# A gated Mamba block and a mixture of experts on one core: epsilon's add on GpSimd, fewer products of zeros, C*h and weight pieces dealt out anew

### Which function is being tuned?

```python
# x (4, 256, 256), ctx (4, 256, 128); 16 states, 256 channels; 8 experts, 2 per token, F = 128
z = layernorm(x)
xi = in_proj_w @ ctx;  u = silu(causal_conv4(xi) + conv_b)
dt_lo, Bm, Cm = split(x_proj_w @ u)
delta = softplus(dt_proj_w @ dt_lo + dt_proj_b);  A = -exp(A_log)
for t in range(256):
    state = state * exp(delta[t] * A) + (delta[t] * u[t]) * Bm[t]
    y[t] = sum_n(state * Cm[t])
y = (y + D * u) * silu(z)
x = x + tanh(g_xattn) * y

h = layernorm(x)                      # (x - mean) / sqrt(var + 1e-5)
w = top-2 softmax weights of h @ router_w, scaled to sum 1
x = x + tanh(g_ffn) * sum_e w[e] * ((silu(h @ gate[e]) * (h @ up[e])) @ down[e])
```

### What does the change do?

Epsilon is added on GpSimd, from a column filled at the start, ahead of the inverse deviation of each sequence. The zeros' products go from 16 to 6 at the second place of body 1 and from 16 to 3 ahead of the tail. One quarter of the third sequence's downs is issued ahead of the last two states' turns instead of two. C*h of states 4 and 6 of body 0, and of states 8 to 10 of the later bodies, is on VectorE; others go to GpSimd. Two of the high pieces and two more of the low ones move from body 0 to body 1.

```diff
-    FCHAIN = 12
-    FVAR = 5
+    FCHAIN = 11
+    FVAR = 4
     ON_DVE = [
-        [n for n in range(NS) if n not in (4, 6)],
-        [1, 4, 7, 10, 13, 15],
-        [1, 4, 7, 10, 13, 15],
-        [1, 4, 7, 10, 13, 15],
+        list(range(NS)),
+        [1, 3, 5, 8, 9, 10, 12, 15],
+        [1, 4, 8, 9, 10, 15],
+        [1, 4, 8, 9, 10, 15],
     ]
-    HIGH_AT = {4: (0,), 5: (1,), 8: (2, 3), 9: (4,), 10: (5,), 13: (6,), 14: (7,)}
-    LOW_AT = [10, 11, 12, 13, 14, 15]
+    HIGH_AT = {4: (0,), 8: (1, 2), 9: (3,), 14: (4,), 15: (5,)}
+    LOW_AT = [10, 11, 12, 13]
+    LOW_THEN = [0, 1, 2, 4]
...
+            gp.memset(eps[:, :], EPS).then_inc(eps_ready, 1)
+            gp.wait_ge(eps_ready, 1)
...
             def inv_std(b):
                 gp.wait_ge(fchain, FCHAIN * b + FVAR)
+                gp.tensor_tensor(fve[:, :], fmv[:, :, 1], eps[:, :].to_broadcast([P, TC]), ALU.add).then_inc(fve_ready, 1)
+                gp.wait_ge(fve_ready, b + 1)
                 gp.tensor_tensor(frs[:, :], fve[:, :], minus_half.to_broadcast([P, TC]), ALU.pow).then_inc(frs_ready, 1)
...
-                    if b == 1 and n < PIECES - len(LOW_AT):
-                        low_weights(len(LOW_AT) + n)
+                    if b == 1 and n in LOW_THEN:
+                        low_weights(len(LOW_AT) + LOW_THEN.index(n))
...
+                    if b == 1 and n < 2:
+                        high_weights(6 + n)
...
                     dve.bn_aggr(fmv[:, t, :], fst[:, t, :]).then_inc(fchain, 1)
-                dve.wait_ge(fchain, k + 2 * TC)
-                dve.tensor_scalar(fve[:, :], fmv[:, :, 1], EPS, None, ALU.add).then_inc(fchain, 1)
...
                     if b == 1 and n == 4:
-                        keep_warm(wb[2], 16)
+                        keep_warm(wb[2], 6)
...
                     if b == B - 1 and n == 15:
                         turn_hidden(b - 1, 2)
                         downs_of(b - 1, 0)
-                        downs_of(b - 1, 1)
...
             turn_hidden(last_b - 1, 3)
-            for q in (2, 3):
+            for q in (1, 2, 3):
                 downs_of(last_b - 1, q)
-            keep_warm(dab[2], 16)
+            keep_warm(dab[2], 3)
```

More of the change, by code:

```diff
@@ L162, in mamba_moe_program @@
         fve = sb("fve", [P, TC])
+        eps = sb("eps", [P, 1])
         frs = sb("frs", [P, TC])
@@ L207, in mamba_moe_program @@
         gs_ready, hid_ready, hidt_ready = sem("gs_ready"), sem("hid_ready"), sem("hidt_ready")
-        fshift_ready = sem("fshift_ready")
+        fve_ready, fshift_ready, eps_ready = sem("fve_ready"), sem("fshift_ready"), sem("eps_ready")
         tail_full, sc_done = sem("tail_full"), sem("sc_done")
```

### Where does the old version spend its time?

One profiled execution on the slowest core, in us unless ns is written; L12 is line 12 of the kernel. 1 busy time (PEld: TensorE's weight loads), 2 busy tenths in 40 slices (PEclk: granted clock), 3 DMA queues, 4 the chain that ended last, 5 costly groups with the idle time before them and its releaser, 6 DMA issues.

```text
span 202.6 us, 2925 instructions
## 1 busy us (share of the span) xinstructions
PE 165.2 (82%) x986; PEld 140.4 (69%) x986; DVE 153.0 (76%) x280; ACT 119.8 (59%) x242; POOL 140.8 (70%) x129
## 2 busy tenths in 40 slices
PE   8479998826258995998689689868986999989994
PEld 8349966715157974887578478657865888978883
DVE  0588979777999679599999959999995994355310
ACT  3369599999922626957563596664639741242320
POOL 0165899999999966999999799999979520200000
PEclk9999999765858999999999999999999999999999
DMA  5907998499413205131304900000100000100001
GB/s 149 318 18 181 408 424 351 193 427 419 163 53 105 104 0 210 73 134 55 157 0 126 340 0 5 0 0 0 48 9 0 0 0 3 52 0 0 0 8 47
DMA packets 6798, 23.20 MB, mean 114 GB/s; under 512 B 1144, under 2 KB 4096, under 8 KB 4736
## 3 DMA queue, kind: packets, MB, share of 16 engines
q1 hardware_dynamic: 5168, 21.69, 28.7%
q10 hardware_dynamic: 1616, 1.33, 2.1%
HBM read 21.84 MB, written 1.18 MB: 114 GB/s over the span
## 4 chain that ended last, share of the span: by engine, by line
PE 36%; DVE 18%; ACT 14%; DMA 10%; issue 10%; POOL 8%; SPq 2%; DVEq 0%; POOLq 0%
DMA raw_gs<-in_w_gate_up 6%; DVE conv_h L645 6%; PE wb L1019 5%; ACT dab L463 5%; PE wb L958 5%; PE wb L960 4%; PE wb L959 4%; POOL dbu L350 4%; DVE hps L645 4%; PE yb L906 4%; DMA conv_h<-in_conv_w_t 3%; POOL ch L360 3%; ACT L558 2%; DVE raw_gs L768 2%; PE wb L1048 2%
## 5 line engine op out<-in xcount | busy, mean ns | idle before, releaser
L350 POOL TENSOR_TENSOR dbu<-du,b_rows 128x512 f32<-128x512 f32 x62 | 78.4, 1280 | 2.7 <-DMA b_rows<-bc_hbm 2.4
L463 ACT ACTIVATE dab<-delta,a_neg 128x255 f32<-128x255 f32 x128 | 54.4, 464 | 39.9 <-DVE conv_h L645 28.5
L360 POOL TENSOR_TENSOR ch<-conv_h,c_rows 128x512 f32<-128x512 f32 x32 | 41.0, 1282 | 11.7 <-DVE conv_h L645 11.7
L906 PE MATMUL yb<-consts_sb,ch 128*128 128x128 f32 x256 | 40.8, 298 | 8.0 <-DVE ch L666 6.2
L906 PEld LDWEIGHTS yb<-consts_sb,ch 128*128 128x128 f32 x256 | 33.9, 154 | 14.4 <-DVE ch L666 7.9
L645 DVE TENSOR_TENSOR_SCAN conv_h<-dab,dbu 128x512 f32<-128x512 f32 x34 | 41.0, 1214 | 2.0 <-ACT dab L463 0.9
L645 DVE TENSOR_TENSOR_SCAN hps<-dab,dbu 128x512 f32<-128x512 f32 x30 | 36.6, 1219 | 3.8 <-ACT dab L463 3.0
L958 PE MATMUL wb<-whi,ctx_hi 128*128 128x512 f32 x56 | 24.1, 430 | 7.5 <-ACT raw_gs L509 5.1
L1019 PE MATMUL wb<-down_sb,raw_gs 128*128 128x256 f32 x112 | 26.3, 380 | 0.0
L768 DVE SCALAR_TENSOR_TENSOR raw_gs<-raw_gs,wt,wb 128x128 f32<-128x128 f32 x56 | 15.5, 339 | 11.0 <-PE wb L960 11.0
L1019 PEld LDWEIGHTS wb<-down_sb,raw_gs 128*128 128x128 f32 x112 | 20.3, 190 | 2.5 <-DVE raw_gs L768 0.3
(11 more groups left out here) (144 smaller groups left out, 245.9 us busy)
## 6 DMA issues: line engine op xcount, KB each, us to landing
b_rows<-bc_hbm SPq DMA_DIRECT2D x7, 1024.0 KB, 5.4
c_rows<-bc_hbm SPq DMA_DIRECT2D x7, 1024.0 KB, 5.0
raw_gs<-in_w_gate_up SPq DMA_DIRECT2D x1, 2048.0 KB, 13.1
x_sb<-in_x ACTq DMA_DIRECT2D x1, 1024.0 KB, 8.8
down_sb<-in_w_down SPq DMA_DIRECT2D x1, 1024.0 KB, 17.0
out<-x_sb SPq DMA_DIRECT2D x3, 256.0 KB, 2.4
conv_h<-in_conv_w_t SPq DMA_DIRECT2D x1, 512.0 KB, 5.8
b_rows<-bc_hbm SPq DMA_DIRECT2D x1, 512.0 KB, 6.3
```

The costliest lines, as they stand in the source:

```text
L350: gp.tensor_tensor(halves(dbu[:, g % RING, :]), du[:, b % 2, :, :], row_of(b_rows, b, n), ALU.mult)\
L360: gp.tensor_tensor(ch[:, g % CHR, :, :], halves(h[:, pool_before(b, n) % HR, :]), row_of(c_rows, b, n), ALU.mult).then_inc(chp_ready, 1)
L463: last = act.activation(dst[:, c, 1:L], delta[:, b, c, 1:L], ACT.Exp, scale=a_neg[:, c, n:n + 1])
L906: return pe.matmul(yb[:, o:o + P], src[:, c, t * P:(t + 1) * P], ident, start=False, stop=stop, is_transpose=True)
```

### How long did it take before?

| what | value |
|---|---|
| median of 3 runs | 204.58 us (204.38 to 205.56) |
| the profiled execution's own time | 204.4 us |
| its span | 202.6 us |
| TensorE busy (matmul) | 165.2 us, 82% |
| VectorE busy | 153.0 us, 76% |
| GpSimd busy | 140.8 us, 70% |
| ScalarE busy | 119.8 us, 59% |
| mean granted clock of TensorE | 0.948 |

### Faster or slower?

| what | before | after |
|---|---|---|
| median | 204.77 us (204.38 to 205.56, 4 runs) | 195.62 us (195.29 to 196.14, 4 runs) |
| the profiled execution's own time | 204.4 us | 195.29 us |
| its span | 202.6 us | 193.5 us |

The account below looks back on a forecast made before the run. VectorE and GpSimd were taken to share the scans' path between a ScalarE-paced first body and a TensorE-paced tail. 5.5 + 0.7 + 1.0 + 2.9 = 10.1 us, from 204.6 to about 194.5 us, range 190.5 to 199.

Parts of the forecast that it names:

- Epsilon: Body 1: VectorE's 4.06 us add is held until GpSimd idles; on GpSimd some 0.2 us, next scan 3.9 us earlier.
- Two low pieces and two products of C and h fewer in body 0 let GpSimd reach it earlier: Body 0: less GpSimd work lets it reach body 1's epsilon add earlier; no size of its own given.
- Body 1's zeros: Body 1: 20 passes of zeros fewer give back about 2.3 us of VectorE's 2.35 us idle for the scores.
- The tail: End: a quarter of downs moved starts the gating 1.8 us earlier; with 26 passes of zeros gone, 2.9 us.
- Dealing: Bodies 2 and 3 gain perhaps 1.0 us, body 0 about 0.7; GpSimd's pace cuts body 1's 6.2 us to 5.5.
- The clock: Body 1's gates and ups: fewer zeros keep TensorE's clock low, their 11 us double, 206 us; unlikely, slower 0.02.

### Why the total was right and its largest term wrong

Main cause: TensorE's products of zeros and the place of one quarter of downs. With those alone put back (32 passes in body 1 and 32 ahead of the tail, two quarters ahead of the last turns) the kernel took 200.42 us instead of 195.62, 4.8 of the 9.15 us that the change gave. The dealing of C*h and weight pieces gave most of the rest: put back whole it cost 4.1 us, put back in two parts 1.1 us (bodies 2 and 3) and 1.3 us (bodies 0 and 1), or 1.6 and 1.7 us by the ratios to the kernel before. Moving epsilon's add, which was forecast as the largest term, gave nothing that can be told from noise: alone in the kernel before, its ratio was 0.9978 (0.9947 to 1.001). With the add back on VectorE the changed kernel took 195.4 us in two executions and 198.6 and 199.1 us in two others; why is not known, so a loss in some executions is not excluded.

- **Epsilon: about 3.9 us forecast in body 1. This step failed.** It said that VectorE was held by GpSimd for 4.06 us and that the next scan would start 3.9 us earlier. The hold was real, and the scan did start 5.1 us earlier (58.00 us instead of 63.09). But the step took a busy row for time on the path. Behind the hold VectorE needs the normalised rows, and these wait for the inverse deviation, which GpSimd reaches in its own order: at 63.25 us before and at 62.88 after. VectorE now idles 3.73 us at that place. The hold cost GpSimd nothing: in the kernel before it ran from one operation to the next until 63.15 us, and the add was done at 63.18. Nor is VectorE always held until GpSimd is idle, as the step had it: with the same add back in the changed kernel it was held 0.88 us, and GpSimd went straight on to its next operation.
- **"Two low pieces and two products of C and h fewer in body 0 let GpSimd reach it earlier": failed.** The inverse deviation of body 1 came 0.37 us earlier. GpSimd idled 3.62 us in body 0 for a high piece of ScalarE, which the change had put off, and three low pieces stood ahead of it in body 1 instead of two. With the four low pieces of body 1 at its states 3 to 6, behind the inverse deviation, this started at 59.09 us and the kernel took 194.03 us.
- **Body 1's zeros, 20 passes fewer, 2.3 us forecast: right.** Putting them back made that body 2.25 us longer, and VectorE's wait of 2.35 us for the scores came back. GpSimd then waited 2.26 us more for VectorE's scans.
- **The tail, 2.9 us forecast: right.** Zeros and quarter put back cost 1.71 us ahead of the last normalisation (forecast 1.8) and 1.17 us behind it (forecast 1.1 as the rest of 2.9). TensorE's stretch of downs and turns ahead of the zeros stayed nearly the same (8.49 us before, 8.22 after); 26 passes of zeros left it.
- **Dealing: 1.0 us forecast for bodies 2 and 3, 0.7 us for body 0, and a loss of 0.7 us to GpSimd's pace in body 1. Mis-sized.** In body 3 it gave 1.29 us. The forecast mechanism held there: two products of 0.69 us left places where VectorE worked without a pause, and the ones that replaced them fell into its wait, which shrank from 2.38 to 0.45 us. In body 1, where a loss was forecast, it gave 1.22 us: between the two inverse deviations GpSimd has one 1.28 us operation less. Ahead of the first it gave 0.18 us. In body 2 it gave nothing: 36.19 us between inverse deviations in the changed kernel, and 36.20 or 36.21 us with the zeros, either part of the dealing or the low pieces altered. That GpSimd sets this pace, as forecast, agrees with its 27 operations of 1.28 us and some 1.4 us of small ones, with 1.1 to 1.2 us of waits for VectorE among them.
- **The clock: rightly held unlikely.** The forecast's way to a slower kernel was a granted clock at its lower level through body 1's gates and ups. With 20 passes fewer the granted clock was 0.87 from 60 to 65 us and 1.00 from there to 95 us, through these gates and ups. Over the whole span it fell from 0.948 to 0.921, with 0.66 from 125 to 130 us; a cost of that cannot be seen, as the changed kernel's fastest execution, 195.29 us, had the lowest clock of its four.

By stages, cut at the starts of the inverse deviations, the change gave 0.37 us ahead of the first inverse deviation, 3.45 us in body 1, 0.46 in body 2, 3.55 in body 3 and 1.27 in the tail. Body 1 is accounted for by zeros (2.25) and dealing (1.22). Body 3 is accounted for by zeros and quarter (1.71) and dealing (1.29), with 0.55 us that no run accounts for. Body 2's 0.46 us fits the epsilon: with the `tensor_scalar` back on VectorE the stage took 36.53 us. The forecast of 10.1 us came close in part by luck: its body 1 was 2.1 us too high, as 3.9 us of epsilon were not there and the dealing gave 1.22 us where a loss of 0.7 us was forecast. Bodies 2 and 3 gave 2.3 us beside the zeros and the quarter, where 1.0 us was forecast. The agreement of the total says little for its terms.

### What carries over to other kernels?

A long row on a busy engine is worth what it delays, not what it lasts: look for the next wait on that engine, ask whose queue ends it, and whether that queue was waiting for the row at all. Fillers that keep TensorE busy are instructions in order like any other; count the ones that stand between data that is ready and the work that takes it. When an in-order engine has a short operation on another engine's path, what matters is how many long ones are queued ahead of it.

### What did the runs show of the hardware?

A `tensor_scalar` of 128x2 float32 on VectorE, with input and output in SBUF, took 0.17 us while GpSimd was idle (in two kernels), and 0.82, 0.83, 0.84, 0.88, 1.12 and 4.06 us while GpSimd worked; a `tensor_reduce` of the same size in the same place took 0.16 us in all four bodies. The Trainium skill, page "SBUF — State Buffer", section "Who interferes with whom", says that `tensor_scalar` can take a port pair that VectorE shares with GpSimd, if its operands meet some conditions, and that `tensor_reduce` never does on this chip; these rows agree. In the five shorter cases the add ended within 0.03 us of the end of the GpSimd operation that was running when it began. Unexpected was the length of the sixth, which lasted from 59.12 to 63.18 us: in the kernel before three further GpSimd operations began and ended while the add was held.

```profile
59.41 1.28 POOL L350 TENSOR_TENSOR dbu<-du,b_rows 128x512 f32<-128x512 f32 x1
60.64 1.28 POOL L360 TENSOR_TENSOR ch<-conv_h,c_rows 128x512 f32<-128x512 f32 x1
61.87 1.28 POOL L350 TENSOR_TENSOR dbu<-du,b_rows 128x512 f32<-128x512 f32 x1
```

The wait is then not bounded by one operation of the other engine, here 1.28 us. What decides between the two is not known.
